# Alternating the two partition halves in the attention matmuls of a transformer layer

**Profiler page.** How to read it: one execution, slowest core, us unless ns; L and a number is a source line. 1 busy time by engine, 2 the same in 40 slices (tenths; PEclk the granted TensorE clock), 3 DMA queues, 4 the chain that set the end, 5 groups by cost and what they waited for, 6 DMA issues and landing times. The chain is left out here.

```text
span 1856.7 us, 23954 instructions; the slowest of 8 cores (1833.8 to 1856.7 us)
## 1 busy us (share of the span) xinstructions
PE 1253.0 (67%) x8095; PEld 704.1 (38%) x8196; DVE 581.8 (31%) x751; ACT 744.9 (40%) x668; POOL 227.0 (12%) x277
## 2 busy tenths in 40 slices
PE   4695577777677767767764039924777799367670
PEld 2342355555454545545442014401222344122220
DVE  0446334454444454545454440021010100112101
ACT  1231788877676767767640013300001133111100
POOL 1000000000101000000102100063000000440404
PEclk9897677787777877878676569976777799789775
DMA  9999432223233333323324522221122022332301
GB/s 152 231 253 282 104 86 70 85 74 92 75 91 97 81 90 87 91 75 92 86 69 150 156 91 77 83 102 45 68 71 104 6 74 74 143 118 91 136 23 45
DMA packets 127062, 186.69 MB, mean 101 GB/s; under 512 B 11104, under 2 KB 93024, under 8 KB 122848
## 3 DMA queue, kind: packets, MB, share of 16 engines
q1 hardware_dynamic: 103632, 131.14, 23.9%
q0 software_dynamic: 23312, 54.01, 10.9%
HBM read 161.53 MB, written 35.65 MB: 106 GB/s over the span
## 5 line engine op out<-in xcount | busy, mean ns | idle before, releaser
L549 ACT ACTIVATE Tst<-spsP 128x1024 f32<-128x1024 f32 x256 | 262.2, 1024 | 169.1 <-PE spsP L540 140.1
L532 PE MATMUL spsP<-QT,KTd 64*128 64x128 bf16 x2304 | 181.5, 233 | 217.1 <-ACT Tst L549 155.8
L1086 PE MATMUL f2ps<-hT,w2b 128*128 128x512 bf16 x1004 | 281.8, 446 | 6.7 <-DMA w2b<-w2q_t 3.4
L1040 PE MATMUL f1ps<-x2bf,w1b 128*128 128x512 bf16 x1003 | 225.5, 385 | 88.0 <-PEq L84 86.7
L568 ACT ACTIVATE Pst<-Tst,cm 128x4608 bf16<-128x4608 f32 x64 | 264.7, 4135 | 13.5 <-ACT Tst L555 13.3
L624 DVE RECIPROCAL den_sb<-pvd 128x256 f32<-128x256 f32 x64 | 112.5, 1758 | 348.9 <-PE pvd L608 348.9
L592 PE MATMUL pvd<-Pst,Vv 128*64 128x256 bf16 x1152 | 195.1, 408 | 2.2 <-DVE OTn L632 2.2
L532 PEld LDWEIGHTS spsP<-QT,KTd 64*128 64x128 bf16 x2304 | 98.7, 98 | 255.5 <-issue 238.8
L1113 ACT CAST t_bf<-x 128x512 bf16<-128x512 f32 x32 | 19.8, 617 | 407.1 <-DVE x L1106 407.1
L1086 PEld LDWEIGHTS f2ps<-hT,w2b 128*128 128x128 bf16 x1024 | 115.2, 113 | 176.2 <-issue 95.9
L1040 PEld LDWEIGHTS f1ps<-x2bf,w1b 128*128 128x128 bf16 x1024 | 101.4, 99 | 212.2 <-issue 94.9
(11 more groups left out here) (80 smaller groups left out, 952.6 us busy)
## 6 DMA issues: line engine op xcount, KB each, us to landing
qin<-w1T SPq DMA_DIRECT2D x64, 512.0 KB, 6.6
qin<-w2T SPq DMA_DIRECT2D x64, 512.0 KB, 5.8
w2b<-w2q_t SPq DMA_DIRECT2D x32, 1024.0 KB, 4.8
w1b<-w1q_t SPq DMA_DIRECT2D x64, 256.0 KB, 2.6
w1q_t<-qout POOLq DMA_DIRECT2D x32, 256.0 KB, 4.6
r1d<-r1f POOLq DMA_DIRECT2D x64, 128.0 KB, 5.3
w2q_t<-qout POOLq DMA_DIRECT2D x32, 256.0 KB, 4.5
outT<-x POOLq DMA_DIRECT2D x4, 2048.0 KB, 7.9
```

The costliest lines, as they stand in the source:

```text
L532: sp=last_in_bank: e.matmul(ps[:, col:col + 128], lhsT, rhs, start=st, stop=sp),
L549: lambda e, ps=ps, kbp=kbp: e.activation(Tst[:, kbp * 1024:(kbp + 1) * 1024], ps[:, 0:1024], AF.Tanh, scale=1.0 / 240.0),
L1040: lambda e, dc=dc, nt=nt, wslot=wslot, pslot=pslot: e.matmul(f1ps[pslot][:, :], w1b[wslot][:, dc * 128:(dc + 1) * 128], x2bf[:, dc * 1024 ...
L1086: lambda e, fc=fc, nt=nt, wslot=wslot, pslot=pslot: e.matmul(f2ps[pslot][:, :], w2b[wslot][:, fc * 128:(fc + 1) * 128], hT[:, fc * 1024 + ...
```

**Starting point.**

| what | value |
|---|---|
| time, median of 2 runs | 1860.11 us (1853.09 to 1867.13) |
| time of the profiled execution | 1858.41 us |
| its span (slowest core; cores 1833.8 to 1856.7) | 1856.7 us |
| PE busy | 1253.0 us, 67% |
| ACT busy | 744.9 us, 40% |
| DVE busy | 581.8 us, 31% |
| score matmuls L532, 2304 | 181.5 us busy |
| mask matmuls L540, 256 | 83.5 us busy |
| pv L592 and denominator L608, 1152 each | 195.1 and 163.3 us busy |
| tanh L549 and exp L568 on ACT | 262.2 and 264.7 us busy |

**Reference program.**

```python
def _L0_attn_ref(x, Wq, Wk, Wv, Wo):      # 16 query heads, 4 KV heads, D = 64
    q = (x @ Wq.T).reshape(b, s, NH, D)
    k = (x @ Wk.T).reshape(b, s, NKV, D)
    v = (x @ Wv.T).reshape(b, s, NKV, D)
    k = jnp.repeat(k, n_rep, axis=2)
    v = jnp.repeat(v, n_rep, axis=2)
    scores = jnp.einsum('bqhd,bkhd->bhqk', q, k) * SCALE
    scores = SOFTCAP * jnp.tanh(scores / SOFTCAP)
    mask = (j <= i) & (j > i - WINDOW)     # WINDOW = 1024
    scores = jnp.where(mask, scores, NEG)
    p = jax.nn.softmax(scores, axis=-1)
    o = jnp.einsum('bhqk,bkhd->bqhd', p, v).reshape(b, s, NH * D)
    return o @ Wo.T
def _L0_ffn_ref(x, W1, b1, W2, b2):        # d_ff = 4096
    h = jax.nn.relu(jnp.einsum('bsd,fd->bsf', x, _quantize(W1)) + b1)
    return jnp.einsum('bsf,df->bsd', h, _quantize(W2)) + b2
# x is (4, 4096, 1024)
x = _layernorm(x + _L0_attn_ref(x, ...), axis=-1)
x = _layernorm(x + _L0_ffn_ref(x, ...), axis=-1)
```

**Modification.** In the scores the loop over the parity moves from the outside to the inside, so that matmuls from partitions 0 to 63 and from 64 to 127 alternate, and the two mask matmuls of an edge piece (kbp 0 and 4) come after all score matmuls of it instead of one after each parity. In pv and in the denominator parity also becomes the inner loop: the two halves of the output partitions alternate for each key block. Number, size and operands of the matmuls stay.

```diff
-                        for par in range(2):
-                            base = par * 64
-                            for a in range(na):
-                                kb = 2 * kbp + a
-                                ca = qt + kb
-                                lhsT = KTd[base:base + 64,
...
-                                for he in range(2):
+                        for a in range(na):
+                            kb = 2 * kbp + a
+                            ca = qt + kb
+                            for he in range(2):
+                                for par in range(2):
+                                    base = par * 64
+                                    lhsT = KTd[base:base + 64,
...
-                            if edge:
-                                moff = 0 if kbp == 0 else 512
+                        if edge:
+                            moff = 0 if kbp == 0 else 512
+                            for par in range(2):
                                 S.do("tensor",
                                      lambda e, ps=ps, par=par, moff=moff: e.matmul(
                                          ps[:, par * 512: par * 512 + 256],
...
-                    for par in range(2):
-                        for rel in range(NREL):
-                            ca = qt + rel
-                            vt = Vv[:, ca * 256 + kv * 64: ca * 256 + kv * 64 + 64]
+                    for rel in range(NREL):
+                        ca = qt + rel
+                        vt = Vv[:, ca * 256 + kv * 64: ca * 256 + kv * 64 + 64]
+                        for par in range(2):
...
-                    for par in range(2):
-                        for rel in range(NREL):
-                            ca = qt + rel
+                    for rel in range(NREL):
+                        ca = qt + rel
+                        for par in range(2):
```

More of the change, by code:

```diff
@@ L504, in emit_scores_acts @@
                         ps = spsP[(5 * g + kbp) % 2]
-                        for par in range(2):
-                            base = par * 64
-                            for a in range(na):
-                                kb = 2 * kbp + a
-                                ca = qt + kb
-                                lhsT = KTd[base:base + 64,
-                                           kv * CTX + ca * 128:
-                                           kv * CTX + ca * 128 + 128]
-                                for he in range(2):
+                        for a in range(na):
[5 more added lines that the diff above has]
+                                    lhsT = KTd[base:base + 64,
+                                               kv * CTX + ca * 128:
+                                               kv * CTX + ca * 128 + 128]
                                     hg = kv * 4 + 2 * he + par
```

**Forecast.** It took ScalarE's waits for TensorE in attention as the bound: 42 us saved over 47 groups with a projection slice and 3 us over the other 17, so 1860 - 45 = 1815 us, range 1775 to 1850 us.

**Effect.** Change in run time: -5.0%.

The kernel takes 1768.06 us (median) against 1861.22 us before; the ratio is 0.950, with a 95% interval of 0.947 to 0.953.

A forecast was written before the change was run, and what follows sets the result against it.

The forecast's parts named there:

- ScalarE waits for TensorE, and the halves can overlap: In attention ScalarE waits for a group's first masked piece; overlapping halves save TensorE 1.2 to 2.0 us a group.
- the clock takes back some 40%: A TensorE that finishes sooner idles longer, so more work runs at 1.2 GHz, which takes back some 40% of the gain.
- most of 1.6 us: Share of ScalarE's wait for late TensorE, 1.6 us a group, that the shorter TensorE work would remove.
- 0.9 us a group: Gain counted for each of 47 groups with a projection slice, 42 us; the other 17 get 0.2 us each.
- the 107.7 us of waits: ScalarE's waits for the next group's first masked piece, 330 to 880 us, 46 groups; about 70 us is TensorE being late.
- the long stalls stay: Four of the waits from 330 to 880 us hold a stall behind VectorE, some 9 us each, which the change leaves.

**Why the prediction was right in direction and wrong in size.**

**The main cause.** The change makes TensorE's chain between two tanh calls shorter, and ScalarE, which waited for that chain, now mostly runs through. In attention ScalarE is busy for 566 us before and after; its idle time fell from 202.5 to 111.2 us on the same core, 91 us, and the time of the kernel by 93 us. What the chain lost is mostly time in which only half of TensorE's array had work: 18 pairs where 36 matmuls had been partly one by one, 3.99 us for 5.07 us at 1.2 GHz in pv and denominator, and 0.82 us for 1.24 us at 2.4 GHz in the first masked piece of a group (a piece of scores with a mask added). Run alone, the new order of the scores took 0.964 of the time before and the new order of pv 0.974; with the new scores but all 18 matmuls of one output half ahead of the other 18, the time was back at 1.002.

By place, ScalarE's 91 us are 65 us of short waits ahead of the tanh calls of pieces 0 to 3, 16 us of six long stalls there (169.1 - 87.8 = 81 us for both), and 10 us ahead of the last pieces (19.9 - 10.0). The forecast had 45 us for the first of these and nothing for the other two.

**Right: ScalarE waits for TensorE, and the halves can overlap.** The forecast named the wait ahead of a group's first tanh, and took 1.2 us off pv and denominator at 1.2 GHz (measured 1.08) and 0.4 us off each masked piece (measured 0.42 for the first). It put these together as 1.2 to 2.0 us of TensorE's time a group, which stands: TensorE's busy time in attention fell from 566.4 to 442.1 us, 1.9 us for each of 64 groups.

The Trainium skill, page "TensorE: Matmul & The Clock Gate", opening of "Part 3: Packing small matmuls — row/col tiling", says that matmuls placed on different tiles of the array run at the same time; the trace agrees (18 pairs in 3.99 us). Its section "The mechanism" says that matmuls start strictly in program order; here they do not. In the run with 18 matmuls of each half in a row, the first of the second half started at 628.36 us, ahead of three earlier ones of the first half, which started at 628.57, 628.78 and 629.00 us. The measurement decides.

**Wrong: the clock takes back some 40%.** This step turned "most of 1.6 us" into 0.9 us a group, and it alone took some 40% off the forecast gain: 45 us, where the short waits fell by 65 us. It was argued from a TensorE that is idle for longer. TensorE's busy share in attention did fall, from 566.4 of 768.8 us to 442.1 of 677.3 us (74% to 65%), but the granted clock was 0.76 before and 0.78 after. Inside the 64 stretches of pv and denominator, where the forecast saw the loss, it was 0.58 before and 0.61 after; one of them ran wholly at 2.4 GHz before, 17 after. From first to last start they add up to 276 us before and 194 us after. So nothing of the whole change's gain was handed back by the clock. A small loss shows only with the new order in pv alone: 0.75 in attention and 0.55 inside pv and denominator. The expected direction was not checked against any row; that is what to blame.

**Wrong: only one of two waits was counted.** The forecast took 1.6 us a group from the 107.7 us of waits between 330 and 880 us, with attention taken to end near 890 us. It ends at 954 us, but that alone cost little: over the whole of it the wait ahead of the first tanh is 140.1 us, 1.5 us a group without the six long stalls, and the sum had all 64 groups in it. What the sum left out is a second wait, 16.3 us ahead of the last piece of a group. After the change no such wait is named, while with pv alone changed it stayed (16.7 us), so it hung on the scores of that piece.

**Wrong: the long stalls stay.** Six times ScalarE stood for 8.4 to 9.9 us, in five of them because TensorE waited for VectorE's statistics. The forecast let these be. They shrank to 5.5 to 7.8 us, 55.6 us before and 39.6 us after in all. TensorE's own wait for VectorE is still 6.73 us in the two stalls below, but it begins earlier: VectorE's chain starts when pv and denominator end, and they now end longer before the exp does. Timeline before, the rows of one stall:

```profile
784.14 4.13 ACT L568 ACTIVATE Pst<-Tst,cm 128x4608 bf16<-128x4608 f32 x1 [0.20 <-ACT Tst L555]
...
787.17 1.76 DVE L624 RECIPROCAL den_sb<-pvd 128x256 f32<-128x256 f32 x1 [3.99 <-PE pvd L608]
...
794.77 0.60 PE L532 MATMUL spsP<-QT,KTd 64*128 64x128 bf16 x4 [6.73 <-DVE rstd_all L758]
...
796.67 2.19 ACT L549 ACTIVATE Tst<-spsP 128x1024 f32<-128x1024 f32 x2 [8.39 <-PE spsP L540]
```

And after:

```profile
711.52 1.17 PE L593 MATMUL pvd<-Pst,Vv 128*64 128x256 bf16 x18
...
712.95 4.13 ACT L569 ACTIVATE Pst<-Tst,cm 128x4608 bf16<-128x4608 f32 x1 [0.20 <-ACT Tst L556]
...
713.61 1.05 PE L698 MATMUL wops<-OTn,wo_bf 128*128 128x256 bf16 x8
...
713.79 1.76 DVE L625 RECIPROCAL den_sb<-pvd 128x256 f32<-128x256 f32 x1 [1.40 <-PE pvd L609]
...
721.38 0.61 PE L532 MATMUL spsP<-QT,KTd 64*128 64x128 bf16 x8 [6.73 <-DVE rstd_all L759]
...
722.63 2.19 ACT L550 ACTIVATE Tst<-spsP 128x1024 f32<-128x1024 f32 x2 [5.54 <-PE spsP L541]
```

The reciprocal that opens VectorE's chain starts 3.0 us after the exp began before, and 0.8 us after it now. That is 2.2 of the 2.85 us by which the stall is shorter; the rest is the masked piece (794.77 to 796.67 is 1.90 us, 721.38 to 722.63 is 1.25 us). Of the 2.2 us, 1.7 us is pv and denominator, and here the clock helped: they took 2.09 us (711.52 to 713.61), all at 2.4 GHz, where they had taken 3.82 us at a mean granted clock of 0.72 (783.17 to 786.99). Three of the six stalls are now as short as this one, 5.54 us; the other three still last 7.5 to 7.8 us.

**What stays open.** Why the clock held while TensorE's busy share fell was not tried, nor why it rose inside pv and denominator with the new scores and fell with the new pv alone. Nor was the 3 us of attention by which moving the masks alone fell short of alternating the scores as well.

**What to carry to other kernels.**

Where matmuls use only half of TensorE's rows or output columns, put the two halves within a few matmuls of each other in program order, and keep any matmul that uses the whole array from standing between them: blocks of four or five per half took 0.950 of the time before, as did strict alternation, while runs of 18 took 1.002 even with the better score order. Ask first which engine waits for that stretch: here the parts alone were worth 67 and 49 us of attention, together 90, because with both parts 34 of the 64 groups have no named wait ahead of their first tanh, and ScalarE's own 566 us stay. Sum a wait over the whole stage that it belongs to, and do not discount a gain for the clock without a row that shows the clock falling.

**What the runs showed of the hardware that was not expected.**

TensorE starts a matmul for the free half of the array ahead of earlier ones of the busy half, but only a few. With runs of 18 the first of the second half passed three earlier ones, and with the old runs of nine the 36 matmuls took 5.07 us, 24 times the 0.213 us between two matmuls of one half at 1.2 GHz. That is what a reach of four gives (36 - 3 x 4, for three changes of half); strictly in order only one pair could run together at each change, 33 times 0.213 us or 7.0 us. Why the reach is about four stays open. With blocks of five and four they took 4.20 us, about one matmul time above the 3.99 us of single alternation.

A stall that looks like another engine's can still shorten: TensorE's wait for VectorE stayed at 6.73 us while ScalarE's fell from 8.39 to 5.54 us, since VectorE's chain was started earlier against the exp.
